# A vision block on one core: the sum of the two factor products of every chunk moves from VectorE to GpSimd

**Profile.** One profiled execution on the slowest core, in us unless ns is written; L12 is line 12 of the kernel. 1 busy time (PEld: TensorE's weight loads), 2 busy tenths in 40 slices (PEclk: granted clock), 3 DMA queues, 4 the chain that ended last, 5 costly groups with the idle time before them and its releaser, 6 DMA issues.

```text
span 1042.0 us, 18973 instructions
## 1 busy us (share of the span) xinstructions
PE 897.4 (86%) x6976; PEld 458.9 (44%) x6976; DVE 735.8 (71%) x1398; ACT 493.1 (47%) x1053; POOL 472.7 (45%) x531
## 2 busy tenths in 40 slices
PE   1528999787968996999999999999999999999465
PEld 0225565445443443444454444444444444444232
DVE  7976987577652167577777877876876876877755
ACT  7572534553442266454554554554544545544420
POOL 3063323355444333454554554545545545545441
PEclk9867999899998998999999999999999999999788
DMA  9923665444655669887788799788788878977642
GB/s 341 359 61 103 202 191 166 142 140 124 190 160 149 187 157 180 170 145 155 145 158 163 130 162 171 128 162 158 148 153 164 147 145 165 144 152 152 125 109 51
DMA packets 370459, 165.50 MB, mean 159 GB/s; under 512 B 324160, under 2 KB 352576, under 8 KB 370368
## 3 DMA queue, kind: packets, MB, share of 16 engines
q1 hardware_dynamic: 370368, 164.30, 70.7%
HBM read 50.87 MB, written 33.69 MB: 81 GB/s over the span
## 4 chain that ended last, share of the span: by engine, by line
PE 58%; DVE 5%; DMA 2%; issue 2%; ACT 1%; POOL 1%; SPq 0%; ACTq 0%; DVEq 0%
PE pj L264 50%; PE pj L1387 3%; PE sc L1366 2%; DMA wt<-psp 1%; DVE negmax L1131 1%; DVE sc L1129 1%; PE ops L1376 1%; DVE tmp L1154 1%; PE ops L1378 1%; PE ops L1377 1%; ACT pr L1274 1%; DMA xs<-x_dram 0%; DMA x_dram<-qs 0%; DVE rden L1141 0%; DVE quant L1090 0%
## 5 line engine op out<-in xcount | busy, mean ns | idle before, releaser
L264 PE MATMUL pj<-wt,xt 128*128 128x512 f16 x1488 | 338.7, 385 | 13.8 <-DMA xt<-xs 8.4
L1012 POOL TENSOR_TENSOR psp<-pr,psp 128x512 f16<-128x512 f32 x128 | 153.1, 1196 | 225.0 <-ACT psp L1279 225.0
L1274 ACT ACTIVATE pr<-sc,negmax 128x128 f32<-128x128 f32 x512 | 145.8, 368 | 230.7 <-DVE negmax L1133 230.6
L264 PEld LDWEIGHTS pj<-wt,xt 128*128 128x128 f16 x1488 | 143.4, 99 | 184.9 <-issue 14.9
L264 PE MATMUL pj<-wt,ot 128*128 128x512 f16 x816 | 186.9, 383 | 13.4 <-DVE tmp L1154 13.4
L264 PE MATMUL pj<-wt,xs 128*128 128x512 f16 x768 | 172.8, 379 | 3.4 <-DMA xs<-x_dram 3.4
L264 PEld LDWEIGHTS pj<-wt,ot 128*128 128x128 f16 x816 | 76.9, 98 | 108.0 <-DVE tmp L1154 19.8
L1012 POOL TENSOR_TENSOR qs<-qr,qs 128x512 f16<-128x512 f32 x64 | 80.0, 1250 | 94.9 <-ACT qs L1267 79.6
L264 PEld LDWEIGHTS pj<-wt,xs 128*128 128x128 f16 x768 | 72.1, 97 | 86.0 <-issue 3.9
L458 POOL TENSOR_TENSOR wt<-wt 128x1024 f16<-128x1024 f32 x24 | 53.0, 2216 | 97.2 <-ACT wt L688 97.0
L1109 DVE SCALAR_TENSOR_TENSOR qr<-pj,coef,sinp 128x256 f32<-128x256 f32 x64 | 30.8, 480 | 92.6 <-ACT sinp L1255 49.8
(11 more groups left out here) (161 smaller groups left out, 1332.1 us busy)
## 6 DMA issues: line engine op xcount, KB each, us to landing
kl<-k_dram SPq DMA_DIRECT2D x23, 512.0 KB, 3.4
k_dram<-kst SPq DMA_DIRECT2D x32, 256.0 KB, 3.4
x_dram<-xs SPq DMA_DIRECT2D x15, 512.0 KB, 3.6
vh_dram<-vh SPq DMA_DIRECT2D x16, 264.0 KB, 3.4
vh<-vh_dram SPq DMA_DIRECT2D x32, 132.0 KB, 2.6
wt<-in_L_attn_wv SPq DMA_DIRECT2D x8, 512.0 KB, 7.5
wt<-in_L_attn_wk SPq DMA_DIRECT2D x8, 512.0 KB, 15.1
wt<-in_L_attn_wq SPq DMA_DIRECT2D x8, 512.0 KB, 9.3
```

The lines of the kernel that those rows point to most:

```text
L264: last = pe.matmul(pj[:, bank], a(k), wt[:, m, k, hf, part], start=(k, n) == (0, 0), stop=(k, n) == (NA - 1, 2))
L1012: pool.tensor_tensor(out_, full, high, ALU.subtract).then_inc(done, 1)
L1274: last = act.activation(pr[:, g % 2, j], sc[:, w % 4, j], ACT.Exp, bias=negmax[:, w, j:j + 1])
```

**Timings so far.**

| what | value |
|---|---|
| time, median of 3 | 1041.66 us |
| the profiled execution's own time | 1043.89 us |
| its span | 1042.0 us |
| busy: PE, DVE, ACT, POOL | 897.4, 735.8, 493.1, 472.7 us |
| stretch 60 to 100 us: PE, DVE, POOL busy | 20.79, 28.30, 23.10 of 40 us |
| stretch 100 to 180 us: PE busy | 39.73 + 38.82 of 80 us |
| stretch 180 to 300 us: PE busy | 30.91 + 34.20 + 34.94 of 120 us |
| stretch 400 to 900 us: PE busy | 485.52 of 500 us |

**Reference program.**

```python
# generation
dtA = A * dt[:, None]
Cc = Bc[None, :, :] * Cc * (jnp.exp(dtA) - 1.0) / A
V = jnp.exp(dtA[:, :, None] * ell)                 # ell = 0..1023, H = 128, N = 64
h = 2.0 * jnp.einsum('chn,hnl->chl', Cc, V).real   # (16, 128, 1024)
# attention, 32 heads of 32, causal
h = h + attention(layernorm(h), wq, wk, wv, wo)
# int8 feed-forward
h = h + ffn(layernorm(h), qweight_t, wscale, bias)
```

**Change tried.** The sum is taken out of VectorE's queue, where it stood between `fa` and `fb`, and put into GpSimd's, behind the inverse root of chunk q-2 and ahead of the low parts of the weight tiles and of the rows. It waits for both products. Its operands, buffers and semaphore stay.

```diff
@@ gpsimd
                     if q >= 2:
                         inverse_root(pool, q - 2, 0)
+                    pool.wait_ge(pq_rdy, q + 1)
+                    pool.wait_ge(rs_rdy, q + 1)
+                    pool.tensor_tensor(mags[:, q % 2], mags[:, q % 2], mags2[:, q % 2], ALU.add).then_inc(sum_rdy, 1)
                     lows(tiles[:ahead])
                     if q >= 2:
                         rows_low(pool, q - 2, rows_of(q - 2), xs_rows)
@@ vector
                     for f, part, kind in ((fa, 0, U), (fb, 1, W)):
-                        if f is fb:
-                            dve.wait_ge(pq_rdy, q + 1)
-                            dve.wait_ge(rs_rdy, q + 1)
-                            tt(mags[:, q % 2], mags[:, q % 2], mags2[:, q % 2], ALU.add).then_inc(sum_rdy, 1)
                         tt(f[:, q % 2], tq[:, kind].unsqueeze(2).to_broadcast([P, HC, NB, NA]),
```

**Forecast.** TensorE was taken to set the generation's pace, except where it waits for VectorE's fb. Terms: -6.8 (six laps) + 0.6 (turned rows) + 1.2 (chunk 2) = -5.0 us, giving 1036.7 us, range 1033.0 to 1041.5 us.

**After the run.** New time over old: 1.0033, so close to no change.

The changed kernel took 1044.44 us (median, 1042.61 to 1047.41) beside 1041.37 us for the kernel before (1040.21 to 1042.88). The ratio is 1.0033 with a 95% interval of 1.0017 to 1.0049: slower by about 3 us, where 5 us less were forecast. Measured again beside other kernels it gave 1.0033 (1.0015 to 1.0050).

A forecast was written before the change was run, and what follows sets the result against it.

The forecast's parts named there:

- the first values would start 1.2 us later: Chunk 2: four low parts start 2.1 us later, lose about 1 us of stalls; full TensorE passes the 1.2 us on.
- six laps of 1.13 us: Later chunks: the sum leaves the chain from norming to fb, so TensorE's products start 1.13 us earlier; 6.8 us gained.
- 0.6 us for the turned rows: Taken off the gain where TensorE next waits for turned rows, since only their low part's earlier end is gained there.
- two terms of the sum: Chunk 2's loss of 1.2 us, and the six later laps' gain of 6.8 us less 0.6 us for turned rows.
- The norming was to get no longer: VectorE's norming already took 2.59 us beside a similar GpSimd operation, so GpSimd's sum of some 2.1 us should not lengthen it.
- these rows ready 0.5 us sooner: GpSimd's rows' low part, alone, needs 2.1 us instead of 3.08 us, so it ends about 0.5 us earlier.
- The rival: Sum and norming take 3.1 us, eating each lap's 1.13 us and delaying first values 2.2 us or more; 1044.5 us; slower 0.10.

**Why the prediction was wrong.**

The forecast was 1036.7 us, 5 us less than before. The kernel got slower by 0.33% (interval 0.17 to 0.49%), about 3 us.

**The main cause.** GpSimd's addition in chunk 2 turns the change from a gain into a loss. With VectorE making the sum in that one chunk and GpSimd in the fifteen others, the kernel is faster than before (ratio 0.9974, interval 0.9959 to 0.9989); with GpSimd in all sixteen it is slower (1.0033). That is 0.59%, some 6 us, for one addition of 2.34 us. In chunk 2 it stands ahead of four low parts of weight tiles and of the low part of the very first rows. From the inverse root ahead of it to the value matmuls that wait for those rows it is 18.71 to 18.73 us in the three traces with GpSimd's addition there and unfilled gaps, and 16.89 to 16.94 us in the five with VectorE's: 1.8 us, the same each time. These value matmuls start on average at 88.84 and at 87.78 us, and near 181 us TensorE is 1.9 us behind (181.80 against 179.86 us on average). The rest of the spread there is that of the first value block, which took 12.8 to 13.3 us in the three traces and 10.5 to 13.5 us in the five: from its end to the value matmuls near 181 us it is 79.9 to 80.3 us in all eight. So the delay of 1.8 us behind the root is shown, and the longer block beside it (13.0 against 12.1 us on average) is too scattered to be put down to the addition. Not tested is what in that chunk's queue costs: the addition was not tried behind the low parts, and no other early chunk was taken out by itself.

**The rest of the 6 us** is not explained. The first matmul behind the generation starts at 312.9 and 312.5 us in the two traces of the changed kernel, at 308.3 us in the one with chunk 2 left to VectorE (an execution of the faster of its two groups), and at 314.6, 313.9 and 312.6 us in the three of the kernel before. So beside the kernel before, the changed one is not behind there. Over the whole span, the first of its traces lies among those of the kernel before (1041.3 us beside 1039.1 to 1042.0 us), and the second (1044.5 us) loses its time behind the generation. One thing that differs there is the granted clock. Behind a wait of 3.4 us for reloaded x rows, a block of 48 matmuls took 10.52 us in the kernel before and 11.79 and 13.44 us in two executions of the changed kernel; the granted clock from 340 to 345 us was 1.00, 0.74 and 0.50. This entry into the attention, from the end of the generation to the first `quant` reduction at some 450 us, took 136.5 and 140.9 us in these two and 134.5 to 136.5 us in three executions of the kernel before. Why the clock falls behind one wait of 3.4 us and not behind another of the same length stays open. So does whether the addition in chunk 2 brings those later falls about by its delay: the single traces are too few for that. Nor is a slow entry peculiar to it: with the sum left out altogether the entry took 140.5 us, in the fastest kernel of all, whose result is incomplete without it. The parts do not add up either: GpSimd's sum in chunks 9 to 15 alone gained 0.25%, in chunks 0 to 8 alone it lost 0.30%, and both together lost 0.33%, so beside the early loss the later gain does not show.

**What the queue reading had right.** The prediction said that in chunk 2 the first values would start 1.2 us later. They came 1.06 us later on average, but this match is partly luck: GpSimd's addition cost 1.8 us there, and the inverse root ahead of it came 0.7 us sooner on average. It said that the later chunks would get some 6.2 us shorter (six laps of 1.13 us less 0.6 us for the turned rows). With idle matmuls that keep TensorE's clock up in two gaps, the later chunks took 127.03 us in place of 132.7 to 133.3 us: 5.6 to 6.3 us less. The sum is right and its make-up is not: two of the laps between value blocks did not get shorter at all (14.97 and 17.49 us in the first trace of the kernel before, 14.95 and 17.58 us with the gaps filled), and three others gained 1.3 to 1.8 us.

**The steps that failed** are two terms of the sum. Chunk 2 was put at a loss of 1.2 us that TensorE would pass on as it is; taking GpSimd's addition out of that chunk alone was worth some 6 us, and why so much stays open. All other chunks were put at 6.2 us of gain, by "six laps give 6.8 us" less 0.6 us; with GpSimd's sum in all of them but chunk 2 the kernel gained 0.26%, some 2.7 us. In the changed kernel itself the later chunks gained 1.2 to 2.0 us (131.25 and 131.50 us in place of 132.7 to 133.3 us). Three things are in this second term.
- The norming was to get no longer beside GpSimd's sum, and took 2.81 us in place of 2.59 us, beside a sum that takes 2.35 us and not the 2.1 us of a low part. In the lap read from both traces (near 285 us), the products came 0.92 us sooner, not 1.13 us. The Trainium skill, page "SBUF — State Buffer", section "SBUF: two separate sides", has VectorE and GpSimd share one port pair, as a lock that one of them holds for a whole instruction, where VectorE's operation is in a 2-port mode or has two inputs in SBUF. The norming, which takes 0.81 us elsewhere and here ends 0.5 us after GpSimd's operation, fits with it in the main; no run shows which mode it is in.
- TensorE came sooner to the value matmuls than the turned rows did. The prediction had these rows ready 0.5 us sooner in a lap, by a shorter low part; counted from the norming's start they were 0.06 us later, since that low part stands behind the sum. From 181 us on the waits for VectorE fell by 8.2 us (17.2 to 9.0 us), and those for the turned rows rose by 4.5 us (4.0 to 8.5 us). The prediction took off 0.6 us for this.
- Behind the two longest of these new waits, of 2.3 us, the clock fell. Two value blocks took 12.17 and 12.15 us in place of 10.53 us, together 3.3 us. No term of the sum had the clock in it.

**The rival was not what happened either.** The prediction's way to a slower kernel was a sum and a norming of 3.1 us, with a first block 2.2 us later. The sum took 2.35 us and the norming 2.81 us, and the first block came 1.8 us later behind its root. Its time, 1044.5 us, is near the 1044.44 us measured, but by luck: moving the sum in chunks 9 to 15 alone made the kernel faster (1038.07 us beside 1042.42 us, ratio 0.9975).

**Filling gaps does not pay it back.** With the clock kept up in three gaps, the changed kernel's generation ended 4.1 us sooner than in a trace without the filling (308.44 against 312.54 us), and the kernel took 1045.18 us beside 1041.71 us, ratio 1.0031, as slow as without. Its entry into the attention took 140.5 us, and the rest from there to the end 594.2 us, 2.3 and 3.1 us more than in the two traces without the filling. With one gap filled in the kernel before, its median rose by 1.8 us (ratio 1.0013, interval 1.0000 to 1.0026), so the filling may itself cost something, and these runs do not tell what the clock's falls cost. Leaving the sum out altogether did help (1036.42 us beside 1042.42 us, ratio 0.9938), although its entry took 140.5 us: it was 2.0 to 3.4 us ahead of the kernel before's three traces at 181 us, and won 7.5 to 8.2 us on them in the later chunks.

**What to carry to other kernels.**

Work moved to an engine with spare time is paid by what stands behind it in that engine's queue: look for the one place where that is a result that the busy engine waits for at once, and leave the work where it was there; here one chunk of sixteen decided the sign, by more than the traces explain. When a wait of TensorE is shortened, ask which wait it meets next, and count the clock behind that one as a term of its own. And where the gain is a few microseconds of a thousand, one trace of each kernel may show the opposite of the medians: compare several, by stretches.

**What was not expected of the hardware.**

- The granted clock behind waits of almost one length differs from kernel to kernel and from execution to execution: after 2.34 us it stayed at 2.4 GHz for one block (10.53 us, with GpSimd in all chunks but 2) and fell for the same block in the changed kernel (12.17 us); after 2.9 to 4.3 us ahead of the first values one queue order gave blocks of 10.53, 12.10, 12.22 and 13.48 us. The Trainium skill, page "TensorE: Matmul & The Clock Gate", section "What's actually happening", says that the number of matmuls at the lower clock at a kernel's start varies from run to run; these rows show the same behind waits in the middle of a kernel.
- A GpSimd addition of 128x1024 took 2.35 us with an fp32 result, where the subtractions with an fp16 result took 2.12 us.
- The attention's loop is steady against all this: from one `quant` reduction to the next, thirteen times in a row, it took 39.9 to 40.0 us in every trace, but for a single step of 41 us in each of three. These three (GpSimd's sum in chunks 0 to 8, and the two with filled gaps) are the ones whose rest took 593.8 to 594.2 us; the others took 590.7 to 592.0 us.
